# The right square of a symmetric kernel matrix in an area of its own, made in another order

### Which function is being tuned?

```python
h = relu(layernorm(x))                                # per graph b
Ws = 0.5 * (adj + swapaxes(adj, -1, -2))
K = Ws * sigmoid(U @ U.T)                             # symmetric, 2048 x 2048 per graph
d = rsqrt(maximum(K.sum(-1), 1e-12))
x = x + w_scale * einsum('bnm,bmc->bnc', K * d[:, :, None] * d[:, None, :], h)
h = relu(layernorm(x)) @ W
e = f_src[:, :, None] + f_dst[:, None, :]             # from leaky_relu(h) @ a
dj = 0.8 * adj + 0.2 * e
att = softmax(where(dj > 0, dj, -1e12), axis=1)
x = x + relu(einsum('bij,bjo->bio', att, h))
```

### What does the change do?

The 64 blocks of rows 0 to 7, columns 8 to 15, leave the rows and lie in a square of their own, with rows outermost for odd graphs and columns outermost for even ones. A row of the square for graph b + 1 thus takes the place of a column of graph b, which is done as soon as its row of the transposed side is turned and eight rows are multiplied. The units are made and loaded in a new order: of the right units four at j = 4 to 7 and four at j = 11, 13, 14, 15; the triangle's units ("near") at j = 8, 9, 10, 12, 15; at the start the right units of graph 1 are made between rows 10 and 17 of graph 0.

```diff
 UNIT = 8
-UNITS = [(r, c, min(c + UNIT, TILES)) for r in range(TILES) for c in range(r, TILES, UNIT)]
+UNITS = ([u for r in range(UNIT) for u in ((r, r, UNIT), (r, UNIT, TILES))]
+         + [(r, r, TILES) for r in range(UNIT, TILES)])
 UNITS_OF = [[n for n, (row, _, _) in enumerate(UNITS) if row == r] for r in range(TILES)]
 PAIR_SLOTS = 3
 ADJT_SLOTS = 4
-assert len(UNITS) % PAIR_SLOTS == 0 and TILES % ADJT_SLOTS == 0
+assert TILES % ADJT_SLOTS == 0
 PAIR_AT = np.cumsum([0] + [2 * (c1 - c0) * P for _, c0, c1 in UNITS]).tolist()
 PAIR_ROW = PAIR_AT[-1]
 
 
 GATE_AT = np.cumsum([0] + [(TILES - r) * P for r in range(TILES)]).tolist()
 
-K_AT = GATE_AT[:8] * 2
-K_ROW = GATE_AT[8]
+K_AT = np.cumsum([0] + [(UNIT - c) * P for c in range(UNIT)]).tolist()
+SQUARE_AT = K_AT.pop()
+K_AT = K_AT * 2
+K_ROW = SQUARE_AT + UNIT * UNIT * P
 
 LEFTS = 3
 LEFT_MAX = [max(r for r in range(TILES) if r % LEFTS == n) for n in range(LEFTS)]
...
-MAKE_NEXT_AT = {8: [0], 9: [1], 10: [2], 11: [3], 12: [4], 13: [5], 14: [6], 15: [7]}
-
-
-def units_of_rows(rows):
-
-    return [n for r in rows for n in UNITS_OF[r]]
+RIGHT_AT = {4: [0], 5: [1], 6: [2], 7: [3], 11: [4], 13: [5], 14: [6], 15: [7]}
+NEAR_AT = {8: [0], 9: [1], 10: [2, 3], 12: [4, 5], 15: [6, 7]}
+
+
+def near(r):
+
+    return 2 * r
+
+
+def right(r):
+
+    return 2 * r + 1
+
+
+def next_units(j):
+
+    return [right(r) for r in RIGHT_AT.get(j, [])] + [near(r) for r in NEAR_AT.get(j, [])]
+
+
...
+def made_in_step(b, j):
+
+    rows = ROWS_AT.get(j, []) if b + 1 < BATCH else []
+    return ([(b + 1, n) for n in own_units(rows[:1])]
+            + [(b + 2, n) for n in next_units(j) if b + 2 < BATCH]
+            + [(b + 1, n) for n in own_units(rows[1:])])
+
+
+def made_first():
+
+    seq = [(0, n) for r in range(UNIT) for n in UNITS_OF[r]]
+    for r in range(UNIT, TILES + 2):
+        seq += [(0, n) for n in own_units([r])]
+        if r >= UNIT + 2:
+            seq.append((1, right(r - UNIT - 2)))
+    return seq + [(1, near(r)) for r in range(UNIT)]
+
+
...
+        def right_blocks(b, r, c0, c1):
+
+            square = k_rows[:, SQUARE_AT:K_ROW].rearrange("p (i k c) -> p i k c", i=UNIT, c=P)
+            return square[:, r, c0:c1, :] if b % 2 else square[:, c0:c1, r, :]
+
+        def k_block(b, c, r):
+
+            if c < UNIT <= r:
+                major, minor = (c, r - UNIT) if b % 2 else (r - UNIT, c)
+                at = SQUARE_AT + (UNIT * major + minor) * P
+            else:
+                at = K_AT[c] + (r - c) * P
+            return k_rows[:, at:at + P]
+
...
             def step(b, l0, more):
                 for j in range(1, TILES):
-                    if l0:
-                        load_pairs_behind(b + 1, units_of_rows(r for r in ROWS_AT.get(j, []) if UNIT <= r < TILES), not more)
+                    made = made_in_step(b, j)
+                    if j < J_RESID:
+                        load_pairs_behind(made)
                     if j == 1 and b > 0:
                         store(b - 1)
                     if j >= 2:
                         load_adjt_behind(b, j - 2, not l0)
-                    if more:
-                        load_pairs_behind(b + 2, units_of_rows(MAKE_NEXT_AT.get(j, [])), False)
+                    if j >= J_RESID:
+                        load_pairs_behind(made)
                     if j == 4 and l0 and b > 0:
                         load_xt(b + 1)
                     if j == J_RESID and b + 3 < BATCH:
...
+            def k_unit(b, n):
+                r, c0, c1 = UNITS[n]
+                if c0 == UNIT and r < UNIT:
+                    return right_blocks(b, r, 0, UNIT)
+                return blocks(k_rows[:, K_AT[r]:K_AT[r] + (c1 - c0) * P])
+
+            def sum_units(made):
+
+                for b, n in made:
+                    r, c0, c1 = UNITS[n]
                     if r == UNIT:
                         dve.wait_ge(s_filled, turned_by(b, UNIT - 1))
                     if r >= UNIT:
                         dve.wait_ge(s_mm0, TILES * b + r - UNIT + 1)
-                    elif n == 0 and b > 0:
+                    elif b > 0 and c0 == UNIT:
+                        dve.wait_ge(s_filled, turned_by(b - 1, UNIT + r))
+                        dve.wait_ge(s_mm0, TILES * (b - 1) + UNIT)
+                    elif b > 0:
                         dve.wait_ge(s_filled, turned_by(b - 1, TILES - 1))
-                        dve.wait_ge(s_mm0, TILES * b - 3)
-                    elif r == 5 and c0 == r and b > 0:
-                        dve.wait_ge(s_mm0, TILES * b)
-                    dve.wait_ge(s_pair[n % PAIR_SLOTS], 16 * (len(UNITS) // PAIR_SLOTS * b + n // PAIR_SLOTS + 1))
-                    at, w = K_AT[r] + (c0 - r) * P, (c1 - c0) * P
-                    p = pair[n % PAIR_SLOTS]
-                    nc.vector.tensor_tensor(k_rows[:, at:at + w], p[:, 0:w], p[:, w:2 * w], ALU.add).then_inc(s_sum, 1)
-
-            def gate_row(b, r):
-
-                for n in UNITS_OF[r]:
-                    _, c0, c1 = UNITS[n]
-                    dve.wait_ge(s_sum, len(UNITS) * b + n + 1)
+                        dve.wait_ge(s_mm0, TILES * (b - 1) + UNIT + r + 1)
+                    i = MADE_NO[b, n]
+                    dve.wait_ge(s_pair[i % PAIR_SLOTS], 16 * (i // PAIR_SLOTS + 1))
+                    w = (c1 - c0) * P
+                    p = pair[i % PAIR_SLOTS]
+                    nc.vector.tensor_tensor(k_unit(b, n), blocks(p[:, 0:w]), blocks(p[:, w:2 * w]),
+                                            ALU.add).then_inc(s_sum, 1)
+
+            def gate_units(made):
+
+                for b, n in made:
+                    r, c0, c1 = UNITS[n]
+                    dve.wait_ge(s_sum, MADE_NO[b, n] + 1)
                     if b == 0:
                         dve.wait_ge(s_drained, GATE_TURNS_BY[r])
-                    at, w = (c0 - r) * P, (c1 - c0) * P
-                    col = 6 * r + (1 if r >= UNIT or c0 > r else 0)
-                    k = k_rows[:, K_AT[r] + at:K_AT[r] + at + w]
-                    nc.vector.tensor_tensor_reduce(k, k, gate[:, GATE_AT[r] + at:GATE_AT[r] + at + w],
-                                                   0.5, 0.0, ALU.mult, ALU.add,
+                    at, w = GATE_AT[r] + (c0 - r) * P, (c1 - c0) * P
+                    col = 6 * r + (1 if c0 >= UNIT else 0)
+                    k = k_unit(b, n)
+                    nc.vector.tensor_tensor_reduce(k, k, blocks(gate[:, at:at + w]), 0.5, 0.0, ALU.mult, ALU.add,
                                                    deg_part[:, col:col + 1]).then_inc(s_k, 1)
 
...
-                    made = MAKE_NEXT_AT.get(j, []) if more else []
+                    made = [(b + 2, n) for n in next_units(j)] if more else []
                     for n, r in rows[:1]:
                         if UNIT <= r < TILES:
                             make_row(n, r)
@@ -599,11 +678,9 @@
                             degree(n, r - 1)
                     if j == J_NEXT and b + 3 < BATCH:
                         mean(b + 3)
-                    for r in made:
-                        sum_row(b + 2, r)
+                    sum_units(made)
                     weigh(b, j - 1)
-                    for r in made:
-                        gate_row(b + 2, r)
+                    gate_units(made)
                     for n, r in rows[1:]:
                         if UNIT <= r < TILES:
                             make_row(n, r)
@@ -635,28 +712,29 @@
...
+                if r >= UNIT + 2:
+                    make_units([(1, right(r - UNIT - 2))])
                 if r == 1:
                     mean(1)
                 if r == 4:
                     variance(1)
             residual(0)
-            make_row(1, 0)
...
-                pe.wait_ge(s_k, len(UNITS) * b + UNITS_OF[r - 1][-1] + 1)
+                pe.wait_ge(s_k, made_by(b, units_of_column(r)))
                 for g in range(TURNS[r])[turns]:
                     k = WORK_AT[b, r] + g
                     free_bank(k)
                     for c in range(4 * g, min(4 * g + 4, r)):
-                        at = K_AT[c] + (r - c) * P
-                        t = pe.transpose(bank(k)[:, (c % 4) * P:(c % 4 + 1) * P], k_rows[:, at:at + P], ident)
+                        t = pe.transpose(bank(k)[:, (c % 4) * P:(c % 4 + 1) * P], k_block(b, c, r), ident)
                     t.then_inc(s_filled, 1)
 
             def multiply_row(b, r, chunks):
```

More of the change, by code:

```diff
@@ L101, with own_units, made_by, units_of_column @@
 NEXT_AT = {10: [1, 2], 11: [3], 12: [4], 13: [5], 14: [6]}
-MAKE_NEXT_AT = {8: [0], 9: [1], 10: [2], 11: [3], 12: [4], 13: [5], 14: [6], 15: [7]}
-def units_of_rows(rows):
-    return [n for r in rows for n in UNITS_OF[r]]
+RIGHT_AT = {4: [0], 5: [1], 6: [2], 7: [3], 11: [4], 13: [5], 14: [6], 15: [7]}
[6 more added lines that the diff above has]
+    return [right(r) for r in RIGHT_AT.get(j, [])] + [near(r) for r in NEAR_AT.get(j, [])]
+def own_units(rows):
```

(64 more changed lines are left out.)

### What does the profiler show before the change?

The page is one execution under the profiler, slowest core; times in us unless marked ns, Lnnn a source line. Parts: engine busy times, 40 slices in busy tenths (PEclk is TensorE's granted clock), DMA queues, the critical chain, the costliest instruction groups (busy, mean ns, idle before and its releaser), DMA issues.

```text
span 1055.6 us, 13719 instructions
## 1 busy us (share of the span) xinstructions
PE 857.1 (81%) x4304; PEld 416.5 (39%) x4304; DVE 855.8 (81%) x1978; ACT 743.9 (70%) x1090; POOL 376.2 (36%) x341
## 2 busy tenths in 40 slices
PE   7879747977799868977799768977799779987765
PEld 3435423443444334433445334433444324443211
DVE  6752379789996999779996999879996999756775
ACT  4424215876789666885789666985788677888996
POOL 3462136305632246305542256305542144311001
PEclk9989667998999898998899899998899899997888
DMA  8653846778877987878878887779878798645773
GB/s 322 242 180 125 324 164 242 287 293 348 308 231 295 352 339 259 300 297 344 311 248 299 329 334 284 287 297 352 315 249 300 276 346 316 223 160 205 254 276 101
DMA packets 49784, 290.63 MB, mean 275 GB/s; under 512 B 5536, under 2 KB 7712, under 8 KB 23072
## 3 DMA queue, kind: packets, MB, share of 16 engines
q1 hardware_dynamic: 49712, 289.76, 74.2%
HBM read 285.54 MB, written 4.19 MB: 274 GB/s over the span
## 4 chain that ended last, share of the span: by engine, by line
PE 35%; DVE 27%; issue 15%; ACT 12%; POOL 8%; DMA 2%; ACTq 0%; POOLq 0%; SPq 0%; DVEq 0%
PE acc L868 12%; PE acc L967 8%; DVE k_rows L459 8%; DVE k_rows L447 8%; PE work L846 7%; ACT adjt L750 6%; DVE adjt L535 5%; ACT adjt L758 3%; ACT left L683 2%; POOL ln_var L367 2%; PE work L1013 2%; POOL scaled L356 2%; PE work L946 2%; PE work L895 1%; POOL deg_inv L339 1%
## 5 line engine op out<-in xcount | busy, mean ns | idle before, releaser
L967 PE MATMUL acc<-adjt,weighed 128*64 128x512 f32 x1024 | 283.7, 675 | 36.9 <-DVE weighed L572 36.8
L339 POOL TENSOR_TENSOR deg_inv<-deg,minus_half 128x1 f32<-128x1 f32 x128 | 130.2, 1017 | 495.7 <-DVE deg L476 493.6
L750 ACT ACTIVATE adjt<-adjt,edge 128x2048 f32<-128x2048 f32 x128 | 255.8, 1998 | 39.1 <-DVE low_b L537 39.1
L683 ACT ACTIVATE left<-work 128x512 f32<-128x512 f32 (+3 forms) x288 | 149.8, 526 | 158.4 <-PE work L846 157.2
L758 ACT ACTIVATE adjt<-adjt,shift 128x2048 f32<-128x2048 f32 x128 | 256.3, 2002 | 4.3
L846 PE MATMUL work<-cst,k_rows 128*128 128x128 f32 x960 | 148.3, 288 | 71.1 <-DVE deg_part L459 65.8
L846 PEld LDWEIGHTS work<-cst,k_rows 128*128 128x128 f32 x960 | 106.5, 145 | 200.8 <-DVE deg_part L459 111.5
L459 DVE CUSTOM_DVE_ANT_0 k_rows<-k_rows,gate 128x1024 f32<-128x1024 f32 (+1 forms) x192 | 182.3, 974 | 2.8 <-ACT gate L802 0.6
L447 DVE TENSOR_TENSOR k_rows<-pair 128x1024 f32<-128x1024 f32 (+1 forms) x192 | 175.9, 942 | 10.6 <-PE work L846 9.8
L868 PE MATMUL acc<-k_rows,scaled 128*64 128x512 f32 (+3 forms) x640 | 180.7, 569 | 3.6 <-POOL scaled L356 3.6
L868 PE MATMUL acc<-left,scaled 128*64 128x512 f32 (+3 forms) x576 | 163.7, 544 | 14.1 <-POOL scaled L356 13.8
(11 more groups left out here) (71 smaller groups left out, 751.8 us busy)
## 6 DMA issues: line engine op xcount, KB each, us to landing
adjt<-adj_t SPq DMA_DIRECT2D x128, 1024.0 KB, 5.0
pair<-adj_pairs SPq DMA_DIRECT2D x80, 1024.0 KB, 7.1
pair<-adj_pairs SPq DMA_DIRECT2D x16, 896.0 KB, 5.5
pair<-adj_pairs SPq DMA_DIRECT2D x16, 768.0 KB, 6.2
pair<-adj_pairs SPq DMA_DIRECT2D x16, 640.0 KB, 4.6
pair<-adj_pairs SPq DMA_DIRECT2D x16, 512.0 KB, 3.8
pair<-adj_pairs SPq DMA_DIRECT2D x16, 384.0 KB, 3.4
x_norm<-x_rows SPq DMA_DIRECT2D x8, 512.0 KB, 8.0
```

The source lines that it names most:

```text
L339: nc.gpsimd.tensor_tensor(deg_inv[:, r:r + 1], deg[:, r:r + 1], minus_half[:, :], ALU.pow).then_inc(s_deg, 1)
L683: nc.scalar.activation(left[:, at:at + w], bank(k)[:, 0:w], ACT.Identity, accum_out=deg_part[:, 6 * r + 2 + g:6 * r + 3 + g]).then_inc(s_d ...
L750: nc.scalar.activation(a, a, ACT.Prelu, bias=edges_of[b % 2][:, j:j + 1], scale=-1.0, alpha=STEEP).then_inc(s_steep, 1)
L967: m = pe.matmul(chunk_of(acc1, q), weighed[j % 2][:, :], adjt[j % ADJT_SLOTS][:, q * CHUNK:(q + 1) * CHUNK], start=(j == 0), stop=False)
```

### How fast was the old version?

| | |
|---|---|
| median of 3 runs (lowest, highest) | 1,056.68 us (1,054.2, 1,060.31) |
| profiled execution: its time, its span | 1,057.69 us, 1,055.6 us |
| busy: TensorE matmul, VectorE, ScalarE, GpSimd | 857.1, 855.8, 743.9, 376.2 us |
| DMA over the span, busiest slice | 275 GB/s, 352 GB/s |
| VectorE busy, first eight of 40 slices, tenths | 6 7 5 2 3 7 9 7 |
| first product of the residual on VectorE | at 103.4 us |

### What was expected?

The prediction took VectorE to bound tiles 8 to 15 and TensorE tiles 4 to 7. Steps 48 us, less 10 for loads, plus 12 at the start, gave 50 us off 1,056.7: 1,006 us, range 985 to 1,036.

### What happened to the run time?

Change in run time: -2.3%.

The kernel takes 1,032.83 us (1,029.24 to 1,036.52) against 1,058.49 us of the kernel before in the same series. The ratio is 0.977 with a 95% interval of 0.9744 to 0.9795: faster by 2.3%, or 25.7 us, where the prediction had 50.7 us (1,056.7 less 1,006).

What follows compares the result with a forecast made beforehand.

Steps and rivals of the forecast that it cites:

- VectorE bounds tiles 8 to 15: Second half of a step: VectorE busy 49.98 of 51 us, TensorE only 37.15, so four right units should move to tiles 4 to 7.
- The start, forecast at 12 us: At the start, all eight right units of graph 1 (20 us) move before the first residual, where VectorE idles; counted 12 us.
- The price of a first half: Tiles 0 to 7: residual starts 1 to 2 us late; 4.2 MB more loads cost 1 to 2 us a step.
- the term of the second half: Tiles 8 to 15: four units leave, each one sum and one gate of 1.26 us, saving 10.1 us a step.

### Why the second half gave 6.6 us and not 10.1

Time from one tile's logits to the next in the second half, mean of steps 1 to 4, beside the blocks made there:

| tile | 8 | 9 | 10 | 11 | 12 | 13 | 14 | 15 |
|---|---|---|---|---|---|---|---|---|
| blocks before | 16 | 15 | 14 | 13 | 12 | 11 | 10 | 9 |
| blocks after | 8 | 7 | 11 | 8 | 7 | 8 | 8 | 11 |
| us before | 11.0 | 7.4 | 7.8 | 8.5 | 8.3 | 7.4 | 7.8 | 9.3 |
| us after | 7.8 | 5.2 | 8.5 | 7.4 | 6.9 | 6.5 | 7.1 | 11.3 |

Tile 10 should fall and rises; tile 15 rises by 2.0 us for two blocks more. At tile 10 VectorE waits for ScalarE's exponentials, by 2.1 us in steps 1 and 4 and by 0.8 in steps 2 and 3. ScalarE is late because it waits for sixteen small matmuls of TensorE (the variance). They took 3.5 us where the granted clock was 0.50, its lower level of 1.2 GHz, and 1.9 us where it was 1.00; TensorE had been idle for 2.4 and 1.3 us just before them. The wait of VectorE and the two of ScalarE in steps 1 and 2, and the two stretches by clock:

```profile
348.20 0.15 DVE L642 TENSOR_SCALAR total_sum<-total_sum 128x1 f32<-128x1 f32 x1 [2.07 <-ACT adjt L836]
...
345.50 0.18 ACT L801 ACTIVATE std_inv<-work 128x16 f32<-128x16 f32 x1 [3.73 <-PE work L1002]
464.57 0.18 ACT L801 ACTIVATE std_inv<-work 128x16 f32<-128x16 f32 x1 [2.10 <-PE work L1002]
...
341.90:345.20 3.30, 3.28 (x16) 3.30 (x17) 3.23 (x8) 0.00 (x0) 0.63 (x1) 0.50 0.83 333
462.60:464.40 1.80, 1.79 (x17) 1.80 (x17) 1.76 (x6) 0.00 (x0) 0.00 (x0) 1.00 1.02 432
```

Before the change these matmuls took 3.5 us too, at 0.50, but VectorE came to tile 10 later and didn't wait: in step 1 they ended 1.6 us into tile 10 before the change and 3.9 us into it after.

VectorE at tile 15 after, in order of time (start, duration):

```profile
500.77 3.47 DVE L523 TENSOR_TENSOR k_rows<-pair 128x1024 f32<-128x1024 f32 x3
504.17 0.14 DVE L642 TENSOR_SCALAR total_sum<-total_sum 128x1 f32<-128x1 f32 x1
504.34 0.16 DVE L645 RECIPROCAL total_sum<-total_sum 128x1 f32<-128x1 f32 x1
504.54 1.51 DVE L651 TENSOR_SCALAR weighed<-hidden,total_sum 128x64 f32<-128x64 f32 x1
505.97 1.21 DVE L536 CUSTOM_DVE_ANT_0 k_rows<-k_rows,gate 128x1024 f32<-128x1024 f32 x1
507.11 0.08 DVE L536 DVE_READ_ACCUMULATOR2_ANT deg_part<- 128x1 f32 x1
507.11 1.48 DVE L536 CUSTOM_DVE_ANT_0 k_rows<-k_rows,gate 128x256 f32<-128x256 f32 x1
508.53 0.08 DVE L536 DVE_READ_ACCUMULATOR2_ANT deg_part<- 128x1 f32 x1
508.53 0.81 DVE L536 CUSTOM_DVE_ANT_0 k_rows<-k_rows,gate 128x128 f32<-128x128 f32 x1
```

and GpSimd in the same stretch:

```profile
502.02 2.08 POOL L438 TENSOR_TENSOR x_norm<-x_norm,ln_var 128x1024 f32<-128x1024 f32 x1
504.06 1.94 POOL L452 TENSOR_TENSOR left<-hidden,flag 128x1024 f32<-128x1024 f32 x1
506.08 5.12 POOL L457 TENSOR_TENSOR left<-left 128x512 f32<-128x512 f32 x4
```

The gate of 128 columns takes 0.81 us here and 0.29 elsewhere, that of 256 columns 1.48 and 0.43, and the weighing of 64 columns, which starts at 504.54 and takes 1.51 us instead of 0.25, ends when GpSimd's L452 does, at 506.0 us. They take turns. The Trainium skill says so: in "SBUF — State Buffer", section "SBUF: two separate sides", the port pair that VectorE and GpSimd share is an exclusive lock for a whole instruction, also for a VectorE instruction with two inputs in SBUF against a GpSimd instruction that reads SBUF; this trace agrees: the gate of 256 columns, which reads two inputs from SBUF, took 1.48 us against 0.43, and the sum of 128 columns, the last of the three above, 1.99 against 0.29. Such turns were there before too. In tile 15 the instructions that waited took 2.9 us more than undisturbed ones before (the weighing and the gate of 128 columns, 1.97 us) and 4.5 us more after (these two, the gate of 256 and the sum of 128); the 1.6 us between them are about what tile 15 grew beyond its two blocks.

Sixth run: the two small units of the triangle leave tile 15.

```diff
-NEAR_AT = {8: [0], 9: [1], 10: [2, 3], 12: [4, 5], 15: [6, 7]}
+NEAR_AT = {8: [0], 9: [1], 10: [2, 3], 12: [4, 5], 13: [6, 7]}
```

> As after, but the last two units of the triangle (256 and 128 columns) are made at tile 13 instead of tile 15. If VectorE and GpSimd take turns at tile 15, so that each more instruction of VectorE there waits for one of GpSimd's, the second half is 1.5 to 2 us shorter and the time falls by 9 to 12 us, to about 1,022. If tile 15 is long for another reason, or the wait only moves to the next instruction, the work is merely moved and the time stays at 1,030 to 1,036 us.

Measured: 1,030.03 us, ratio 0.9737 (0.9716 to 0.9757), which isn't told from after. Tile 15 fell from 11.3 to 9.6 us, but tile 13 rose from 6.5 to 7.7 and tile 14 from 7.1 to 8.0 (a wait for pair loads, 0.6 to 1.4 us in three of the four steps), and the second halves are 60.1 us. What stands behind tile 15 then is a chain: after the last gate VectorE has nothing to do until ScalarE has copied the source rows of the next graph, and ScalarE waits for the matmuls that spread these rows, sixteen in 3.74 us at a granted clock of 0.50. VectorE, ScalarE and TensorE at that place:

```profile
616.01 1.21 DVE L536 CUSTOM_DVE_ANT_0 k_rows<-k_rows,gate 128x1024 f32<-128x1024 f32 x1
...
619.70 1.72 DVE L614 CUSTOM_DVE_ANT_0 adjt<-adjt,src_row 128x1024 f32<-128x1024 f32 x1 [2.47 <-issue]
```

```profile
617.34 0.58 ACT L818 ACTIVATE exps<-work 128x512 f32<-128x512 f32 x1 [1.82 <-PE work L1025]
618.95 0.58 ACT L818 ACTIVATE exps<-work 128x512 f32<-128x512 f32 x1 [1.03 <-PE work L1025]
...
615.17 3.74 PE L1025 MATMUL work<-cst,cols 128*128 128x128 f32 x16 [5.58 <-ACT src_row L818]
```

The turns with GpSimd are there, but taking VectorE's work away from them brings nothing that can be measured. What the two places would give at the full clock no run tested.

### Why was the prediction only half right?

The main cause of the outcome: of VectorE's work on K, four units a graph moved out of the second half of each step (a step is one graph's pass through the tiles 0 to 15 of layer 1), the tiles 8 to 15, where VectorE sets the pace. That shortened these halves from 66.8 to 60.2 us, 39.3 us in six steps. Making the first graph's right units earlier at the start brought 12.0 us more (with the old start put back and all else kept the kernel took 1,044.87 us against 1,032.83; its runs spread over 8 us, so the 12.0 is good to some 4). About half of this was paid back in the first halves, tiles 0 to 7, which grew from 52.3 to 55.9 us in five steps (18.1 us) and by about 6.6 us in the first step, as the kernel with the old start shows it. These terms leave 26.6 us, less 2.2 us by which the second half of the seventh step, which makes no units of rows 0 to 7, grew; 25.7 us were measured.

- That VectorE bounds tiles 8 to 15 and the work should leave them: right. These halves fell in every one of the six steps.
- The start, forecast at 12 us: right in size, 12.0 us with the steps of the new kernel.
- The price of a first half, forecast at 1 to 2 us because VectorE's added work starts the residual late and 1 to 2 us for the loads: measured 3.6 us in steps 1 to 5, at the upper end. Both mechanisms were there, but they don't add: the half ends when the later of the two is done. That is the load of adjacency tile 8, which took 10.2 us from issue to landing instead of 6.5, because three or four loads were in flight ahead of it instead of one to three (315 GB/s instead of 267 over the half, 368 GB/s at its end). VectorE itself could have begun tile 8 after 54.3 us, against 52.0 before. With VectorE's work on the four moved units cut to an eighth the kernel took 1,030.67 us, with their loads cut to an eighth 1,025.92 us, with both cut 1,011.07 us, and only then did the first half return to 52.6 us. So VectorE's idle time was not free for the taking.
- The step that failed is the term of the second half: one sum and one gate of 1.26 us for each unit, "four cost 4 x 2.52 = 10.1 us", counted six times in full, 60.6 us. It measured 39.3 us, 3.5 us less a step; all other terms together were within 5 us. In steps 1 to 4 the halves fell by 6.7 us, and the traces lay the 3.4 us short out so. A duration was taken for a price: instructions of 1.22 us follow each other after 1.14 us (a gate starts at 505.97, what follows it at 507.11; the medians of the kernel before are 1.13 for sums and 1.14 for gates), so a unit is worth 2.28 us, the four of them 9.1, and 1.0 us was never there. Tile 10 makes three blocks fewer and should lose 3 x 0.286 = 0.9 us (2.28 us for eight blocks, 0.286 a block), but gained 0.8: VectorE there waits 0.8 to 2.1 us for ScalarE's exponentials, a wait that was hidden under the work; behind them stand sixteen small matmuls of TensorE, at half the full clock where the wait was 2.1 us and at the full clock where it was 0.8. Tile 15 makes two blocks more, worth 0.6 us, and grew by 2.0: GpSimd runs there, VectorE's instructions take turns with it, and those that waited lost 4.5 us instead of 2.9. These are 1.0 + 1.6 + 1.4 us, less 0.9 us at tile 8, where the residual no longer waits for TensorE; the rest is spread.
- This last account is read from the traces, from the times of the tiles and of the instructions in them; no run took tile 10's wait away. That GpSimd's turns are a loss that could be had back isn't shown: with the two small units moved from tile 15 to tile 13 the kernel took 1,030.03 us, because tiles 13 and 14 grew by 2.0 us and tile 15 came down to 9.6 us only, where the copy of the source rows on ScalarE, behind TensorE at half its clock, ends the wait.

The sum as it should have stood: 39 us from the second halves, 12 from the start, less 25 for the first halves, 26 us in all.

### What carries over to other kernels?

Work that leaves a bound stretch is worth the distance from one start to the next, not the duration of the instruction, and less again where another engine's chain lies just under it: look tile by tile at what would end next. Idle time of an engine in another stretch is a place for work only if what comes with the work, here its loads, has room there too; ask how many loads will stand in front of the one that is read next. When two limits lie at nearly the same height, taking one away shows little (2.2 us for VectorE's work here, 6.9 for the loads, 21.8 for both), so take both away before calling either innocent.

### What did the runs show of the hardware?

In the kernel whose VectorE work was cut, a 1 MB adjacency tile that was issued behind two more loads took over 10 us until its reader could begin (issued at 552.78, read from 563.30 us), where the median adjacency tile of that run landed in 5.5 us and the median pair load of the same size in 6.8; meanwhile the DMA engines were 1.00 busy at 415 GB/s. Short VectorE instructions suffer most in proportion from turns with GpSimd: in tile 15 a gate of 128 columns took 0.81 us after and 1.97 us before, instead of 0.29 us. Sixteen matmuls of two columns took 3.5 us at a granted clock of 0.50 and 1.9 us at 1.00. And the order of sizes in a ring of three load buffers may count: with the small unit ahead of the large one in each row VectorE waited 18.1 us for pairs, against 0.4 us before.
